# Attention over head pairs: full-precision TensorE work gathered into four of sixteen slots

### Which function is being tuned?

```python
q_lat = einsum('bhsd,hdr->bhsr', q_nope, wuk)          # 64 latent features per head
scores = q_lat @ c_kv.T + q_rope @ k_rope.T            # causal, 1024 x 1024 per head
probs = softmax(scores / sqrt(192))
out_lat = probs @ c_kv                                 # 64 features
out = (out_lat @ wuv).reshape(b, s, H * DV) @ w_out
```

### Which lines change?

The jobs of the slots are placed anew. TensorE's fp32 work stands in slots 1 (`fuse_q` and the whole first `attend`), 4 (`fuse_out` and all near transposes, now two jobs `T_0`, `T_1` for the own pair), 9 and 11 (the second `attend`). The queries of the next pair's first half are in slots 3 and 6, outputs in 7, 8 and 10. VectorE's `latent_weights` goes from slot 3 to slot 1, ahead of `turn_far` of units 13 to 15, which are all in slot 1 now, as is `scale_attended`. ScalarE rounds the rotary weights in slot 8.

```diff
 def slot_jobs(g, u):
...
-    names += ["m"] * (u == 2 and nxt) + ["n"] * (u == 3 and old)
+        names = {0: ["A_1"], 1: ["B_1"], 4: ["v_0", "v_1"]}.get(u, []) + names
+    names = ["n"] * (u == 4 and old) + names + ["m"] * (u == 1 and nxt)
     if nxt:
-        names += {4: ["a_0"], 5: ["b_0"], 12: ["a_1"], 13: ["b_1"]}.get(u, [])
+        names += {3: ["a_0"], 6: ["b_0"], 12: ["a_1"], 13: ["b_1"]}.get(u, [])
...
# TensorE
+            def turn_block(g, i):
+
+                pe.wait_ge(exped, UNITS * g + 2 * i + 2)
+                o = open_job(g, f"T_{i}")
+                for x in range(2 * (i + 1)):
+                    h, j = x // (i + 1), x % (i + 1)
+                    mm = pe.transpose(o[:, x * P:(x + 1) * P], probs(2 * i + h)[:, j * P:(j + 1) * P], id32[:, :])
+                mm.then_inc(job_done, 1)
...
-                if u == 0 and old:
+                if u == 1 and nxt:
+                    fuse_q(g + 1, g)
+                if u == 1 and old:
                     start_attend0(g - 1)
-                    attend(g - 1, 0, 0, 2)
-                if u == 1 and old:
-                    attend(g - 1, 0, 2, 4)
-                if u == 2 and nxt:
-                    fuse_q(g + 1, g)
-                if u == 3 and old:
+                    attend(g - 1, 0, 0, 4)
+                if u == 3 and nxt:
+                    query(g + 1, 0, 0, g)
+                if u == 4 and old:
                     fuse_out(g - 1, g)
-                if u in (4, 5) and nxt:
-                    query(g + 1, 0, u - 4, g)
-                if u == 6 and old:
+                if u == 4:
+                    turn_block(g, 0)
+                    turn_block(g, 1)
+                if u == 6 and nxt:
+                    query(g + 1, 0, 1, g)
+                if u == 7 and old:
                     output(g - 1, 0, g)
-                if u == 7 and old:
+                if u == 8 and old:
                     output(g - 1, 1, g)
-                if u == 8 and old:
+                if u == 10 and old:
                     output(g - 1, 2, g)
                 if u == 9 and old:
                     start_attend1(g - 1, g)
-                    attend(g - 1, 1, 0, 2)
-                if u == 10 and old:
-                    attend(g - 1, 1, 2, 4)
+                    attend(g - 1, 1, 0, 4)
...
# ScalarE
-                if u == 2 and nxt:
+                if u == 1 and nxt:
                     latent_weights(g + 1, g)
...
-                if u == 3 and old:
+                if u == 2 and old:
                     round_attended(g - 1, 0)
+                if u == 4 and old:
                     round_n(g - 1, g)
-                if u in (4, 5) and nxt:
-                    copy_query(g + 1, 0, u - 4, g)
+                if u == 4:
+                    put_down_block(g, 0)
+                    put_down_block(g, 1)
+                if u in (3, 6) and nxt:
+                    copy_query(g + 1, 0, u // 6, g)
...
-                if u == 13 and g + 2 < PAIRS:
+                if u == 8 and g + 2 < PAIRS:
                     rotary_weights(g + 2)
...
# VectorE
-                if u == 0 and old:
+                if u == 1 and old:
                     turn_far(g - 1, 13)
-                if u == 1 and old:
                     turn_far(g - 1, 14)
                     turn_far(g - 1, 15)
-                if u == 2 and old:
+                if u == 1 and old:
                     scale_attended(g - 1, 0)
+                if u == 3 and old:
+                    invert(g - 1, 1)
                 if u == 4 and old:
                     rest_of_n(g - 1, g)
-                    invert(g - 1, 1)
...
                     mask_unit(g, u)
-                    if u == 3 and g + 1 < PAIRS:
+                    if u == 1 and g + 1 < PAIRS:
                         latent_weights(g + 1, g)
                     put_down(g, u)
                     extra(g, u)
```

### Where does the old version spend its time?

How to read it: one execution, slowest core, us unless ns; L and a number is a source line. 1 busy time by engine, 2 the same in 40 slices (tenths; PEclk the granted TensorE clock), 3 DMA queues, 4 the chain that set the end, 5 groups by cost and what they waited for, 6 DMA issues and landing times.

```text
span 684.2 us, 11062 instructions
## 1 busy us (share of the span) xinstructions
PE 650.9 (95%) x3215; PEld 443.6 (65%) x3215; DVE 546.6 (80%) x1209; ACT 468.4 (68%) x1008; POOL 436.2 (64%) x390
## 2 busy tenths in 40 slices
PE   7977999999999999999999999999999999978995
PEld 3565666676767676767666676666666766544874
DVE  1598788888888888888888888888888888858665
ACT  2368777685858586868677777868595858555524
POOL 1007959686777868595959595868777686403551
PEclk9999999999999999999999999999999999999999
DMA  8466748375655657484837483747566554851003
GB/s 305 128 182 157 181 105 193 113 181 154 164 170 141 193 133 192 117 207 109 210 98 206 108 195 107 190 136 181 152 153 182 139 156 122 236 131 33 1 1 123
DMA packets 91514, 102.37 MB, mean 150 GB/s; under 512 B 13888, under 2 KB 74688, under 8 KB 91200
## 3 DMA queue, kind: packets, MB, share of 16 engines
q1 hardware_dynamic: 85696, 93.81, 52.1%
q10 hardware_dynamic: 5760, 7.87, 3.9%
HBM read 35.83 MB, written 2.23 MB: 56 GB/s over the span
## 4 chain that ended last, share of the span: by engine, by line
PE 65%; POOL 10%; DMA 6%; ACT 6%; issue 5%; DVE 5%; SPq 3%; ACTq 0%; POOLq 0%; DVEq 0%
PE bank_ps L606 15%; PE bank_ps L583 9%; PE bank_ps L585 7%; PE bank_ps L587 7%; DMA swp<-raw 4%; POOL raw L1085 3%; POOL swp L1081 3%; POOL raw L1082 3%; PE bank_ps L629 3%; PE bank_ps L630 3%; PE bank_ps L631 3%; PE bank_ps L723 2%; SPq L451 2%; PE bank_ps L564 2%; ACT far_sb L912 1%
## 5 line engine op out<-in xcount | busy, mean ns | idle before, releaser
L1209 DVE CUSTOM_DVE_ANT_0 bank_ps<-bank_ps,maskrow 128x128 f32<-128x128 f32 (+7 forms) x256 | 194.9, 762 | 79.0 <-PE bank_ps L587 77.6
L912 ACT ACTIVATE far_sb<-bank_ps,low_col 128x1024 f32<-128x1024 f32 (+3 forms) x128 | 121.7, 951 | 89.9 <-DVE low_col L1209 89.9
L606 PE MATMUL bank_ps<-turned,values 128*64 128x512 f32 (+3 forms) x768 | 142.8, 501 | 2.0 <-ACT turned L928 2.0
L583 PE MATMUL bank_ps<-key_hi,q_hi 128*128 128x512 f32 (+5 forms) x384 | 123.5, 376 | 10.2 <-ACT far_sb L912 5.7
L1227 DVE STREAM_TRANSPOSE far_sb<-far_sb 128x1024 f32<-128x1024 f32 (+3 forms) x124 | 127.8, 1040 | 0.5
L583 PEld LDWEIGHTS bank_ps<-key_hi,q_hi 128*128 128x128 f32 x384 | 66.4, 189 | 80.3 <-issue 53.2
L1081 POOL TENSOR_TENSOR swp<-swp,cos_sin 64x512 f32<-64x512 f32 x60 | 77.1, 1285 | 60.8 <-DMA swp<-raw 55.8
L585 PE MATMUL bank_ps<-key_lo,q_hi 128*128 128x512 f32 (+5 forms) x384 | 111.1, 343 | 0.0
L587 PE MATMUL bank_ps<-key_hi,q_lo 128*128 128x512 f32 (+5 forms) x384 | 110.8, 343 | 0.0
L1092 POOL TENSOR_TENSOR q_lo<-raw,q_hi 128x512 fp32r<-128x512 f32 x60 | 76.5, 1286 | 47.1 <-ACT q_hi L867 45.7
L606 PEld LDWEIGHTS bank_ps<-turned,values 128*64 128x64 f32 x768 | 48.6, 137 | 68.6 <-issue 61.8
(11 more groups left out here) (166 smaller groups left out, 1103.8 us busy)
## 6 DMA issues: line engine op xcount, KB each, us to landing
turned<-far_sb SPq DMA_DIRECT2D x192, 128.0 KB, 2.9
turned<-far_sb SPq DMA_DIRECT2D x180, 96.0 KB, 2.2
turned<-far_first SPq DMA_DIRECT2D x192, 56.0 KB, 2.3
qw_sb<-in_qw SPq DMA_DIRECT2D x16, 576.0 KB, 4.3
ow_sb<-in_ow SPq DMA_DIRECT2D x16, 576.0 KB, 6.2
att<-inv_rows SPq DMA_DIRECT2D x64, 128.0 KB, 3.2
swp<-raw ACTq DMA_DIRECT2D x120, 64.0 KB, 2.6
y<-in_x SPq DMA_DIRECT2D x1, 2048.0 KB, 12.2
```

What stands on the lines that cost most here:

```text
L583: pe.matmul(o, q_hi[:, h, qs], key_hi[:, h, keys], start=True, stop=False)
L606: mm = pe.matmul(bank_ps[R * h:R * h + R, ATT_BANK, s:], values[:, j, :], turned_keys(c, h, j), start=(j == 0), stop=(j == 4 * c + 3))
L912: act.activation(o, scores, ACT.Exp, scale=-1.0, bias=low_col[:, u:u + 1], accum_out=sum_col[:, u // 8, column(u):column(u) + 1]).then_inc ...
L1209: dve.tensor_tensor_reduce(out=o, in0=o, in1=maskrow[:, S - width(u):], scale=-SCALE, scalar=BIG, op0=ALU.add, op1=ALU.min, accum_out=low_ ...
```

### How long did it take before?

| | |
|---|---|
| profiled execution | 686.05 us, span 684.2 us |
| busy PE / DVE / ACT / POOL | 650.9 (95%) / 546.6 (80%) / 468.4 (68%) / 436.2 us (64%) |
| granted TensorE clock | 0.988 |
| PE waits found from 100 to 600 us | 1.3, 0.9 and 0.8 us in total |
| starts of a middle pair's scores on PE | slot 0 at 322.01, slot 4 at 328.35, slot 7 at 334.23 us |
| mask 128x128 / 128x256 / 128x384 of that pair on DVE | 0.29 / 0.40 / 0.57 us |

### Faster or slower?

Run time went up by 7.6%.

The changed kernel takes 738.47 us (median of 4 runs, 736.16 to 739.8) against 685.31 us before: a ratio of 1.076 (95% interval 1.0742 to 1.0777), 53 us slower.

The account below looks back on a forecast made before the run. TensorE, busy 95% of the span, was taken as the bound. Per pair 3.2 + 1.0 - 0.8, less small slack, say 3.1 us; over 14 pairs 43 us, giving 728 us, range 700 to 745.

Parts of the forecast that it names:

- VectorE's idle time: Slot 1: VectorE, wanting ScalarE's latent weights ahead of the block transposes, stands idle from about 323.5 until they end near 326.9.
- The late exponential and TensorE's wait: Unit 2's exponential comes 9.3 us into the pair; TensorE, with about 6.1 us of work, waits about 3.2 us before unit 4's scores.
- The further microsecond: Slot 4 hangs on a late unit 3 and the fused output's evictions: another 1 us per pair by slot 7.
- The gain of the passages: TensorE: about four fewer fp32-to-rounded stretches per pair, both ways, save about 0.8 us per pair, 12 us over 15 pairs.
- The way to a faster kernel: ScalarE starts the pair earlier, rotary rounding being in slot 8; VectorE's wait disappears, kernel takes 675 us; chance of faster 0.13.

### Why was the prediction right in its cause and low in its size?

**The main cause.** The kernel became slower because VectorE's latent weights were put in slot 1 ahead of the block transposes, while ScalarE, which rounds the first half of them, reaches its own part only some 4.4 us into the pair. With that one block moved behind the transposes and the scaling, and everything else of the change kept, the kernel took 687.6 us instead of 738.5: 50.9 of the 53 us are its doing. With ten unused matmuls in TensorE's wait, which kept the clock up, the changed kernel took 729.1 us. So 9.4 of the 50.9 us are the low TensorE clock behind the wait. The other 41.5 us are the wait itself and what comes with it: by the profiles of the two kernels TensorE is idle 34 us longer, and some 7 us are longer steps that were not traced further.

**VectorE's idle time was right.** It was forecast to stand idle from about 1.5 to 4.9 us into a pair. The trace of the changed kernel shows 3.51 us of idle time that ends 4.97 us into it (314.83 less 309.86).

**The late exponential and TensorE's wait were right.** Unit 2's exponential was forecast for 9.3 us into the pair, and TensorE, with 6.1 us of work up to unit 4's scores, was to wait 3.2 us there. The exponential ended about 9.5 us in, and TensorE waited 2.40 us there and 0.63 us before the query of slot 3, 3.03 us in all. Its work up to these scores was 6.6 us (9.61 less 3.03).

**The further microsecond came from another cause, and its size was luck.** It was to be a chain of late exponentials and evictions in slots 4 to 7. The profile lists no wait of TensorE there. Instead the granted clock fell to 0.50 behind the wait in 9 of 14 pairs, which cost 9.4 us, or 0.67 us per pair, as measured by filling the wait. The prediction has no low clock. The Trainium skill, "TensorE: Matmul & The Clock Gate", Part 1, names 1.2 and 2.4 GHz as the two states and says that the low one is the default, from which activity releases the engine. The rows agree on the two levels, and the kernel with the filled wait agrees that activity keeps the clock up. They also show that the same 2.4 us wait left the clock at 1.00 in 5 of 14 pairs.

**The gain of the passages was sized too high.** The forecast was 0.8 us per pair, 12 us in all, from fewer passages between fp32 and rounded work: about four fp32 stretches fewer per pair at 0.2 us each. The traces show nine stretches per pair before and four after, five fewer. Even so, with the latent weights moved last in slot 1, TensorE was busy 643.4 us against 650.9, 7.5 us less or 0.5 us per pair, and a pair took 36.14 us (79.85 to 513.51 over 12 pairs) against 36.25 us before: the query of slot 3 waited 8.3 us in all for its weights. That wait went away when VectorE did its latent weights between the transposes and the scaling, and ScalarE copied its last kept block after its latent weights. A pair then took 35.87 us, so 0.38 us per pair came through.

**The first two pairs were left out.** In that last variant the third pair's scores begin at 108.13 us, where they began at 104.31 us before: 3.8 us are lost by then, and the later pairs gain little more than that back, so that the kernel took 684.5 us, 1.3 us less than the kernel before. In the first pair TensorE waits 3.1 us and 1.4 us before its near transposes for ScalarE's copies; in the kernel before it had one such wait, 2.1 us before the values' transposes. The changed kernel has the same two waits. What makes the second pair longer was not traced.

**The sum.** Forecast was 3.1 us per pair and 43 us, 728 us. Measured is 39.8 us per pair (mean of 12, from the fused outputs' starts at 81.18 and 559.05) against 36.25 us (73.39 to 508.36), 3.6 us more, or 50 us over 14 pairs. The wait, the low clock and the gain that came through give 3.03 + 0.67 - 0.38, or 3.3 us; the other 0.3 us per pair was not traced. Besides the further microsecond, which had another cause, two terms failed: the gain (12 us forecast, 0.38 us per pair measured at best) and the first two pairs, which the sum left out. The way to a faster kernel that was named, ScalarE starting its pair earlier because the rotary rounding had moved, did not happen: unit 0's exponential began 1.84 us into the pair after the change (311.70 less 309.86) and 1.83 us before it (323.84 less 322.01).

### What carries over to other kernels?

When work is moved to an earlier place in an engine's list, ask when its operands are ready there, measured against the backlog of the engine that makes them, and what stands behind it in the list. A block of 0.6 us put ahead of 2.4 us of independent transposes cost 51 us over the kernel; behind them it cost next to nothing. A saving on the bounding engine is only worth what the waits behind it let through: here 7.5 us less busy time left the kernel 2 us slower than before, and with one more wait taken away it was 1.3 us faster.

### What did the runs show of the hardware that was not expected?

- A wait of 2.4 us on TensorE was followed by a granted clock of 0.50 for about 3 us in 9 of 14 pairs, and by 1.00 in the other 5. With 2.4 us of unused matmuls in its place the clock was 1.00 in every pair that waits here, and the kernel was 9.4 us faster for more work.
- A shorter wait can be followed by it too: in the kernel with only the latent weights early, the clock was 0.50 from 306.6 to 309.0 us after a wait of 1.34 us, though in the pair before, after the same wait, it was 1.00. It fell in 3 of its 14 pairs with this wait.
